# The experts' loop over six tiles written out for 39 tiles, with the expert codes of eight tiles each read ahead

### What is the reference?

```python
def reference(x, ctx, ...):
    x = x + xattn(layernorm(x), ctx, ctx, Wq, bq, Wk, bk, Wv, bv, Wo, bo)
    h = layernorm(x)
    ...
    logits = flat @ router_w.T + router_b
    topk_vals, topk_idx = jax.lax.top_k(logits, 2)
    topk_w = jax.nn.softmax(topk_vals, axis=-1)
    for e in range(8):
        cw = jnp.sum(jnp.where(topk_idx == e, topk_w, 0.0), axis=-1)
        y = gelu(flat @ w1[e].T + b1[e], approximate=False)      # 128 -> 512
        y = y @ w2[e].T + b2[e]                                  # 512 -> 128
        out = out + y * cw[:, None]
    return x + layernorm(out + h, ln_w, ln_b)
```

### What does the change do?

The loop over six steps becomes 39 + 5 steps written out, with constants where the loop's counter stood. The codes are read at fixed places: tiles 0, 8, 16, 24 and 31. TensorE and ScalarE read all five before step 0, VectorE the first before its last additions on `x1` and the others at steps 4, 12, 20 and 28. `GAP_FILL` goes from 36 to 24, and TensorE does three filling products (`CODE_FILL`) behind each of its five reads. SyncE and GpSimd are as before.

```diff
--- before.py
+++ after.py
@@ -51,7 +51,7 @@
             19: (12,), 20: (13,), 21: (14,), 22: (15,)}
 SLOT_AT = 408
 TOTAL_AT = SLOT_AT + 3 * EXPERTS
-GAP_FILL = 36
+GAP_FILL, CODE_FILL = 24, 3
 
 RESIDUALS = {2: (0, 1)} | {v: (2 * v - 4, 2 * v - 3) for v in range(3, 10)}
 SCALE = float(HD) ** -0.5
@@ -254,7 +254,7 @@
             nc, stack, x1, top, w_hi, w_lo, row_sb, col_sb, b1_sb, slot_rows, rows_out, y_rows, out,
             totals=psV[:, TOTAL_AT:TOTAL_AT + EXPERTS], totals_ps=slot_ps, last_top=top_i_ready,
             psX=psA, psH=[psG[:, g] for g in range(3)], psY=[psG[:, 3], psQ, psM],
-            w2=w_raw[:, EXPERTS:2 * EXPERTS], w2_in=wraw_in,
+            w2=w_raw[:, EXPERTS:2 * EXPERTS], w2_in=wraw_in, warm=warm,
             y_back=w_raw[:, 0:EXPERTS].rearrange("p e f -> p (e f)").rearrange("p (t i d) -> p t i d", i=2, d=D),
             weighted=x_sb, mixed=x_res, normed=blank[:].rearrange("p n c -> p (n c)")[:, 0:TOKENS]
             .rearrange("p (t d) -> p t d", d=D),
@@ -740,13 +740,15 @@
 
 
 def experts(nc, stack, x1, top, w_hi, w_lo, row_sb, col_sb, b1_sb, slot_rows, rows_out, y_rows, out, totals, totals_ps, last_top,
-            psX, psH, psY, w2, w2_in, y_back, weighted, mixed, normed, scaled):
+            psX, psH, psY, warm, w2, w2_in, y_back, weighted, mixed, normed, scaled):
 
 
     GROUP = 6
     OUT_LAG = 5
     CODED = 8
     CODES = SLOT_TILES - CODED + 1
+
+    CODE_AT = [min(k, CODES - 1) for k in range(0, SLOT_TILES, CODED)]
     def sb(name, shape, dt=F32):
         return stack.enter_context(nc.sbuf_tensor(name, shape, dt))
 
@@ -826,41 +828,20 @@
     result_ready = sem("result_ready")
     stored = sem("stored")
 
-    FIRST, LAST = 9, SLOT_TILES
-
-    def steps(engine, step, end):
-
-        for v in range(FIRST):
-            step(v, v, 0)
-        with engine.Fori(0, (LAST - FIRST) // GROUP) as i:
-            for k in range(GROUP):
-                step(i * GROUP + (FIRST + k), FIRST + k, i)
-        for v in range(LAST, end):
-            step(v, v, 0)
-
-    def runs(v0, lag):
-        return FIRST <= v0 < FIRST + GROUP or 0 <= v0 - lag < SLOT_TILES
-
-    def first_coded(v0):
-
-        first = v0 - (v0 - FIRST) % GROUP - OUT_LAG
-        return first if FIRST <= v0 < LAST else min(max(first, 0), CODES - 1)
-
-    def asks(v0):
-        return v0 == 0 or (v0 - FIRST) % GROUP == 0
-
-    def coded(engine, v, v0):
-
-        at = v - OUT_LAG if FIRST <= v0 < LAST else first_coded(v0)
-        return engine.value_load(e_code[0:1, bass.ds(at, 1)], min_val=0, max_val=E ** CODED - 1)
-
-    def expert_of(code, v0, lag):
-
-        return (code >> (3 * (v0 - lag - first_coded(v0)))) & (E - 1)
-
-    def uses(v0, lag, i):
-
-        return i * (GROUP // 3) + (v0 - lag) // 3
+    def steps(step, end):
+
+        for v in range(end):
+            step(v)
+
+    def runs(v, lag):
+        return 0 <= v - lag < SLOT_TILES
+
+    def code_of(engine, k):
+        return engine.value_load(e_code[0:1, CODE_AT[k]:CODE_AT[k] + 1], min_val=0, max_val=E ** CODED - 1)
+
+    def expert_of(codes, t):
+        k = min(t // CODED, len(CODE_AT) - 1)
+        return (codes[k] >> (3 * (t - CODE_AT[k]))) & (E - 1)
 
     out_t = out.rearrange("(t p) d -> p t d", p=P)
     y_t = y_rows[0:2 * TOKENS].rearrange("(t p i) d -> p t i d", p=P, i=2)
@@ -975,44 +956,44 @@
         all_before()
         chained(v_.tensor_tensor(wt[:, 1, :], wt[:, 0, :], ratio[:], ALU.mult))
         all_before()
+        dve.wait_ge(tab_ready, 1)
+        first_code = code_of(v_, 0)
         for k in range(BLOCKS):
             v_.tensor_tensor(x1[:, quad(k), :], x1[:, quad(k), :], ln_b.unsqueeze(1).to_broadcast([P, BT, D]),
                              ALU.add).then_inc(x1b_ready, 1)
-        dve.wait_ge(tab_ready, 1)
-
-        code = [0]
-
-        def step(v, v0, i):
-            if asks(v0):
-                code[0] = coded(v_, v, v0)
-            if runs(v0, 2):
-
-                r = (v0 - 2) % 3
+        expert_codes = [first_code]
+
+        def step(v):
+            if v % CODED == 4 and len(expert_codes) < len(CODE_AT):
+                expert_codes.append(code_of(v_, len(expert_codes)))
+            if runs(v, 2):
+
+                r = (v - 2) % 3
                 dve.wait_ge(xg_ps, v - 1)
                 v_.tensor_copy(xg_hi[r][:], psX[:, 0:P]).then_inc(xghi_ready, 1)
                 dve.wait_ge(xghi_ready, v - 1)
                 v_.tensor_tensor(xg_lo[r][:], psX[:, 0:P], xg_hi[r][:], ALU.subtract).then_inc(xg_ready, 1)
-            if runs(v0, 3):
-                xb = xg[(v0 - 3) % GROUP]
-                expert = expert_of(code[0], v0, 3)
+            if runs(v, 3):
+                xb = xg[(v - 3) % GROUP]
+                expert = expert_of(expert_codes, v - 3)
                 v_.tensor_tensor(xb, xb, b2_all.rearrange("p (e d) -> p e d", e=E)[:, bass.ds(expert, 1), :]
                                  .rearrange("p a d -> p (a d)"), ALU.add).then_inc(xb_ready, 1)
 
-                v_.tensor_tensor(dst[(v0 - 3) % GROUP][:], xg_row[(v0 - 3) % GROUP][:, D:ROW],
-                                 empty_row[:, bass.ds(v - 3, 1)], ALU.min).then_inc(dst_ready, 1)
-
-            if runs(v0, OUT_LAG):
-
-                r = (v0 - OUT_LAG) % 3
+                v_.tensor_tensor(dst[(v - 3) % GROUP][:], xg_row[(v - 3) % GROUP][:, D:ROW],
+                                 empty_row[:, v - 3:v - 2], ALU.min).then_inc(dst_ready, 1)
+
+            if runs(v, OUT_LAG):
+
+                r = (v - OUT_LAG) % 3
                 dve.wait_ge(xb_ready, v - (OUT_LAG - 1))
                 dve.wait_ge(y_ps, v - (OUT_LAG - 1))
-                if v0 >= OUT_LAG + 3:
-
-                    dve.wait_ge(y_out[r], uses(v0, OUT_LAG, i) * 16)
-                v_.tensor_tensor(y[r][:], psY[r][:, 0:D], xg[(v0 - OUT_LAG) % GROUP],
+                if v >= OUT_LAG + 3:
+
+                    dve.wait_ge(y_out[r], (v - OUT_LAG) // 3 * 16)
+                v_.tensor_tensor(y[r][:], psY[r][:, 0:D], xg[(v - OUT_LAG) % GROUP],
                                  ALU.add).then_inc(y_ready, 1)
 
-        steps(dve, step, SLOT_TILES + OUT_LAG)
+        steps(step, SLOT_TILES + OUT_LAG)
 
         def finish(k):
             if k == BLOCKS - 1:
@@ -1072,6 +1053,7 @@
         act.wait_ge(ratio_ready, 1)
         a.activation(table_load[:], gap[:, 0:1], ACT.Gelu)
         act.wait_ge(tab_ready, 1)
+        expert_codes = [code_of(a, k) for k in range(len(CODE_AT))]
 
         def normalise(k):
             act.wait_ge(onmr_ready, k + 1)
@@ -1080,19 +1062,15 @@
                                     scale=orstd[:, t:t + 1])
             last.then_inc(normed_ready, 1)
 
-        code = [0]
-
-        def step(v, v0, i):
-            if asks(v0):
-                code[0] = coded(a, v, v0)
-            if not runs(v0, 3):
+        def step(v):
+            if not runs(v, 3):
                 return
-            r = v0 % 3
-            expert = expert_of(code[0], v0, 3)
+            r = v % 3
+            expert = expert_of(expert_codes, v - 3)
             a.copy(b1_now[r][:], b1_sb[:, bass.ds(expert, 1), :].rearrange("p a c -> p (a c)")).then_inc(b1_ready, 1)
             act.wait_ge(b1_ready, v - 2)
             act.wait_ge(h_ps, v - 2)
-            if v0 >= OUT_LAG + 1:
+            if v >= OUT_LAG + 1:
 
                 act.wait_ge(y_ps, v - 5)
             for c in range(FC):
@@ -1100,7 +1078,7 @@
                                     bias=b1_now[r][:, c:c + 1])
             last.then_inc(gelu_ready, 1)
 
-        steps(act, step, SLOT_TILES + 3)
+        steps(step, SLOT_TILES + 3)
         for k in range(BLOCKS + 2):
             if k < BLOCKS:
                 act.wait_ge(back_in[k], 16)
@@ -1115,26 +1093,27 @@
         pe.wait_ge(tab_ready, 1)
         pe.wait_ge(w2_in, 16 * PAIRS)
 
-        code = [0]
-
-        def step(v, v0, i):
-            if asks(v0):
-                code[0] = coded(t_, v, v0)
-            if runs(v0, 2):
-
-                r = (v0 - 2) % 3
-                r = (v0 - 2) % GROUP
-                pe.wait_ge(xg_in[r], (i + (v0 - 2) // GROUP) * 16 + 16)
-                if v0 > 2:
+        expert_codes = []
+        for k in range(len(CODE_AT)):
+            expert_codes.append(code_of(t_, k))
+            for _ in range(CODE_FILL):
+                t_.matmul(psH[0], warm[:, 0:P], warm[:], start=True, stop=True)
+
+        def step(v):
+            if runs(v, 2):
+
+                r = (v - 2) % GROUP
+                pe.wait_ge(xg_in[r], (v - 2) // GROUP * 16 + 16)
+                if v > 2:
                     pe.wait_ge(xg_ready, v - 2)
                 t_.transpose(psX[:, 0:P], xg[r], id32).then_inc(xg_ps, 1)
-            if runs(v0, 3):
-
-                r = v0 % 3
-                expert = expert_of(code[0], v0, 3)
-                if v0 < FIRST or v0 >= LAST:
+            if runs(v, 3):
+
+                r = v % 3
+                expert = expert_of(expert_codes, v - 3)
+                if not runs(v, 2):
```

(14 more changed lines are left out.)

### What did one profiled run look like?

One profiled execution on the slowest core, in us unless ns is written; L12 is line 12 of the kernel. 1 busy time (PEld: TensorE's weight loads), 2 busy tenths in 40 slices (PEclk: granted clock), 3 DMA queues, 4 the chain that ended last, 5 costly groups with the idle time before them and its releaser, 6 DMA issues.

```text
span 246.9 us, 7350 instructions
## 1 busy us (share of the span) xinstructions
PE 189.4 (77%) x2159; PEld 148.9 (60%) x2160; DVE 164.2 (66%) x706; ACT 122.2 (49%) x401; POOL 123.5 (50%) x190
## 2 busy tenths in 40 slices
PE   7476988888987899868798979898989999850000
PEld 2355777676766778554345869787868779640000
DVE  3379899999997769766675535464545655410993
ACT  2245666676664456333304646455545646411851
POOL 4457566565877643757730334344344435360490
PEclk9759999999999569995589999999999999996555
DMA  5674999763324100110112112212121212105423
GB/s 155 191 236 185 362 356 361 293 244 129 88 77 139 35 12 24 45 33 21 58 35 64 44 44 67 65 53 75 45 64 43 75 53 64 45 33 193 158 60 110
DMA packets 21034, 27.37 MB, mean 111 GB/s; under 512 B 2848, under 2 KB 16416, under 8 KB 19984
## 3 DMA queue, kind: packets, MB, share of 16 engines
q1 hardware_dynamic: 18448, 22.23, 27.6%
q0 software_dynamic: 2272, 4.67, 5.7%
q10 hardware_dynamic: 288, 0.14, 0.4%
HBM read 12.40 MB, written 14.63 MB: 109 GB/s over the span
## 4 chain that ended last, share of the span: by engine, by line
PE 48%; DVE 32%; DMA 7%; issue 6%; POOL 4%; ACT 1%; SPq 1%; DVEq 0%; POOLq 0%; ACTq 0%
PE psQ L1156 6%; PE psG L1156 6%; DVE nmax L486 5%; PE psM L1156 5%; PE psG L1143 5%; DVE qbd L500 5%; DVE att L464 5%; PE psG L738 4%; PE psV L682 4%; PE psG L1145 3%; PE psG L1144 3%; DMA ctx<-ctxT 3%; POOL slot_rows L366 2%; PE psA L1130 2%; DVE x_res L1052 2%
## 5 line engine op out<-in xcount | busy, mean ns | idle before, releaser
L911 POOL DMA_INDIRECT y_rows<-y,dst x39 | 37.3, 957 | 58.8 <-DVE y L1012 54.3
L1099 ACT ACTIVATE h<-psG,b_now 128x128 f32<-128x128 f32 x156 | 44.6, 369 | 41.6 <-PE psG L1145 36.1
L366 POOL DMA_INDIRECT slot_rows<-xrow,pos x32 | 31.9, 997 | 8.5 <-issue 8.2
L682 PE MATMUL psV<-vbd,pT_all 128*128 128x136 f32 (+3 forms) x256 | 35.9, 294 | 0.0
L682 PEld LDWEIGHTS psV<-vbd,pT_all 128*128 128x128 f32 x256 | 33.7, 203 | 1.0
L1143 PE MATMUL psG<-xg_hi,w_hi 128*128 128x128 f16 x156 | 30.9, 222 | 0.2 <-issue 0.2
L1145 PE MATMUL psG<-xg_hi,w_lo 128*128 128x128 f16 x156 | 30.5, 219 | 0.0
L1144 PE MATMUL psG<-xg_lo,w_hi 128*128 128x128 f16 x156 | 30.5, 219 | 0.0
L486 DVE TENSOR_REDUCE nmax<-psG 128x16 f16<-128x1024 f32 x16 | 19.6, 1225 | 4.6 <-PE psG L622 4.1
L570 ACT ACTIVATE pT_all<-psG 128x1024 f32<-128x1024 f32 x16 | 16.4, 1024 | 9.0 <-PE psG L644 9.0
L500 DVE TENSOR_SCALAR qbd<-q_parts,cst 128x256 f16<-128x256 f16 x64 | 17.9, 374 | 0.6
(11 more groups left out here) (153 smaller groups left out, 444.0 us busy)
## 6 DMA issues: line engine op xcount, KB each, us to landing
slot_rows<-blank SPq DMA_DIRECT2D x8, 1032.0 KB, 5.9
w_raw<-w_ffn SPq DMA_DIRECT2D x16, 256.0 KB, 3.3
xg_row<-slot_rows SPq DMA_DIRECT2D x39, 64.5 KB, 1.8
w_raw<-y_rows SPq DMA_DIRECT2D x4, 512.0 KB, 5.5
x_sb<-x_rows SPq DMA_DIRECT2D x4, 256.0 KB, 3.4
ctx<-ctxT SPq DMA_DIRECT2D x16, 64.0 KB, 2.8
row_sb<-rows SPq DMA_DIRECT2D x1, 827.5 KB, 6.2
out<-x SPq DMA_DIRECT2D x3, 256.0 KB, 2.3
```

The costliest lines, as they stand in the source:

```text
L366: g.indirect_dma_start(slot_rows, bass.IndirectOffsetOnAxis(pos[:, t, i:i + 1], 0), xrow[:, t, i, :], None).then_inc(rows_out, 16)
L682: last = t_.matmul(psV[:, P + 34 * hp:P + 34 * upto].rearrange("p (h b c) -> p b h c", b=2, c=17), pT[s2][:, hp // 2, P * (hp % 2):P * (hp ...
L911: g.indirect_dma_start(y_rows, bass.IndirectOffsetOnAxis(dst[u % GROUP][:], 0), y[u % 3][:], None).then_inc(y_out[u % 3], 16)
L1099: last = a.activation(h[r][:, P * c:P * c + P], psH[r][:, P * c:P * c + P], ACT.Gelu, bias=b1_now[r][:, c:c + 1])
```

### How fast was the old version?

| | |
|---|---|
| time, median of 3 | 247.1 us (246.31 to 247.38) |
| profiled execution, its own time | 249.03 us |
| its span | 246.9 us, 7350 instructions |
| TensorE products busy | 189.4 us (77%) |
| VectorE busy | 164.2 us (66%) |
| ScalarE, GpSimd busy | 122.2 us (49%), 123.5 us (50%) |
| mean granted TensorE clock | 0.885 of full |
| granted clock, 130.5 to 214 us | 1.00 |
| TensorE busy, 154 to 166 us | 10.89 of 12.00 us |

### What happened to the run time?

Change in run time: -3.2%.

| | before | after |
|---|---|---|
| time, median | 247.24 us (246.31 to 247.81) | 239.23 us (238.95 to 239.48) |
| ratio after to before, 95% interval | | 0.9679 [0.9647, 0.9712] |
| profiled execution, its own time | 249.03 us | 239.48 us |
| span, instructions | 246.9 us, 7350 | 237.7 us, 7096 |
| first filling product starts | 120.4 us | 117.8 us |

A forecast was written before the change was run, and what follows sets the result against it. TensorE was taken to set the pace in the experts' stage, held by read and jump at each pass. The terms -8.8 + 1.5 and a few tenths gave about -7: 239.8 us, range 236.8 to 243.5.

The forecast's parts named there:

- price whole passes: Experts' loop on TensorE: steps behind the idle one are slow too; 143.55 to 157.16 is 13.61 us for six tiles, against 11.8.
- The stretch from tile 7 to tile 38 loses up to 8.8 us: Experts' stage: 31 steps in 69.5 us take 60.8 at 1.96 each, without read or jump in TensorE's way.
- a few tenths: Experts' stage: cost in us of new waits on row loads that lose their slack.
- The 1.96 us for a step: Experts' stage: a tile's time inside one pass of the loop, with TensorE's products back to back.
- The start gives back 1.5 us: Ahead of tile 0: three more fills (0.87 us) and five reads in a row make the first transpose about 1.5 us later.
- 0.29: Start on TensorE: us per filling product, from 36 in 10.40 us; 39 in all cost about 0.9 us more.
- The wait for tile 7's rows stays: Ahead of tile 7's start at 143.55 us: the wait for its rows remains after the change; no size given.
- Straight code might be supplied no faster than the step after a jump: 39 written-out steps: perhaps 2.4 us each, stretch 74.4 us, kernel near 253 us; slower was given 0.05.
- The sum, about -7: Whole kernel: -8.8 + 1.5 and a few tenths for new waits on row loads, about -7 us.

### Why was the prediction right, and where its steps missed?

**The outcome.** The prediction gave 239.8 us (236.8 to 243.5) and the kernel took 239.23, from 247.24. The main cause is the one that it named in kind: TensorE's sequencer was held at each pass of the loop, and no longer is. By size the read of the expert code is the larger part and the loop the smaller. It shows in the first three steps of a pass, from the one that reads the code on (means of four passes). They took 7.6 us in the kernel before. With the loop written out and every code still read where the loop had read it, they took 6.9 us, and 7.0 with only TensorE's reads there: 0.6 to 0.7 us a pass for the loop. With TensorE's reads ahead of the first step and a ring of eight row buffers they took 5.95: 1.0 us a pass for the read. Together that is 1.6 to 1.7 us a pass. The converse agrees: with each code read twice in the loop they took 8.3 us, 0.7 us for each further read.

Over whole passes the split is blurred by late rows. The five passes from tile 7 to tile 37 took 66.8 to 67.5 us before, 66.1 and 65.4 in the two written-out kernels with reads inside, 62.7 and 62.1 in the changed kernel, all with six buffers, and 59.3 with eight. Reads inside the steps together with eight buffers wasn't run.

**Why a read costs more than itself.** TensorE's sequencer issues its instructions ahead of the engine: with 36 fills in front of the five reads and none behind them, the first transpose still started right at the end of the fills. In the loop TensorE idles behind "issue" at the step of a read (0.66 us in the kernel before, 1.3 to 1.4 us with two reads), and the two steps behind still take 2.6 and 2.2 us instead of 1.9 to 2.0. Where only those reads were inside, the steps ran 2.23, 2.54, 2.19, 1.99 us. That these two steps are slow is measured; that it is the sequencer regaining its lead is how I read it, since the work it does on each tile's weight addresses wasn't varied alone. The prediction was right to price whole passes and not the idle time shown.

**Point by point.**

- *The stretch from tile 7 to tile 38 loses up to 8.8 us (69.5 to 60.8).* The mechanism was right, the size was not: it lost 4.9, to 64.7 us. The failed term is the price of new waits on row loads, put at "a few tenths"; it came to about 3 us. With six row buffers a tile's rows can only be asked for when the result six tiles back is done. Chain of waits of the changed kernel (start, us, what):

```profile
154.25 0.30 DVE y L993
154.57 0.28 SPq L856
154.87 0.15 SPq L856
155.28 2.70 DMA xg_row<-slot_rows
158.03 0.33 PE psA L1109
```

  The result is added at 154.25, SyncE reads an address, and this load takes 2.70 us where the median is 1.8. At the median it would have landed at about 157.1, and at 1.93 us for the step the tile was due at about 157.5: by that estimate the slack was 0.4 us. The transpose is 0.6 us late, and the next step takes 0.5 us more too. With eight buffers the 30 steps took 59.3 us, or 1.98 us each: late rows took back about 3 us (62.7 and 62.1 against 59.3) of what the change had freed. The 1.96 us for a step was right.
- *The start gives back 1.5 us (39 fills instead of 36, five reads in a row).* Wrong: it gave back nothing, 10.0 us from first fill to first transpose against 10.2. The reads run on the sequencer while TensorE works off fills issued before. The three further fills cost nothing either, which was in part luck: the 39 took 10.2 us and the 36 had taken 10.4, because the granted clock rose from 0.50 to 1.00 at about 121.0 us, 3.3 us behind the first fill, and not at 125.4 us, 5.0 us behind it. A fill takes 0.43 us at the lower level and 0.21 to 0.23 at the upper, so 0.29 was a mixture of both. With no fills behind the reads and 36 ahead, the first transpose still followed the last fill at once. The other bound of the start is SyncE, which reads its row addresses one behind another at 0.55 us each: two more of them, with eight buffers, delayed the first load by 1.2 us.
- *The wait for tile 7's rows stays.* Wrong in part: tile 0 to tile 7 took 12.9 us in the trace used, 12.4 and 12.5 in two more of the kernel before, 11.8 and 12.0 after. Some 0.5 us of the 1.1 was one slow load (3.70 us); the rest is about the size of a read and jump in the step to tile 7, which the prediction left out.
- *Straight code might be supplied no faster than the step after a jump (253 us).* It didn't happen: with eight row buffers every step of the straight code from tile 4 on took 1.7 to 2.2 us.
- *The sum, about -7.* The 239.8 us is 247.1 - 8.8 + 1.5, without the few tenths for late rows; with them it would be 240.1. The part of the kernel behind the first fill became 6.5 us shorter (126.0 to 126.5 us before, 119.7 to 119.9 after), so the sum came near by luck, as errors offset each other: 3.9 too much in the long stretch, against 1.5 of cost at the start that wasn't there and about 1 us in the first seven tiles that wasn't counted. The measured 8.0 us holds 1.5 more, from outside the steps that were priced.

**What stays open.** The medians differ by 8.0 us, 1.5 us more than that. The rest lies ahead of the fills, in the attention, whose code is the same. There the kernel before varies with where TensorE's granted clock falls: with 0.50 of full from 84 to 90 us the fills began at 120.4 us, with 1.00 at 116.3. The changed kernel began them at 117.4 and 117.8, and its eight timings lie within 1.0 us, those of the kernel before between 244.4 and 249.8. But the kernels that differ from it only behind that point began their fills anywhere from 117.7 us (TensorE's reads inside) to 121.3 (all reads inside), and the one without fills behind the reads took 237.3 to 241.6 us. So the early start is not shown to belong to the change. The changed kernel measured again had a ratio of 0.9724 [0.9613, 0.9835], and 6.5 of 247.2 us would be 0.974. Another 0.3 us lies outside the span (the time is 2.1 us longer than the span before, 1.8 after). Of the 8.0 us only 6.5 are explained by the part behind the first fill. What the two parts of a pass cost is shown; how much of the loop's share is the jump, and that the two slow steps behind a read are the sequencer catching up, is not.

### What carries over to other kernels?

- A read of a value into a register cost 0.55 us on SyncE and 0.7 to 1.0 us in TensorE's steps, and on TensorE it is seen only as "issue" in the idle time and as slower steps behind it. In a stage that TensorE paces at 2 us a step, take such reads out of the steps and put them behind work that is already queued; there they were free. The loop itself was worth 0.6 to 0.7 us a pass of six steps.
- When steps get faster, work out anew the slack of every ring of buffers. Here a third to a half of what the change freed came back as late rows, and two more buffers took that off the stage, but their address reads, done ahead one by one, then delayed the start.
- Compare the steps where the cost arises and not only whole stretches: with six buffers late rows hid much of what the loop had cost (0.1 to 0.4 us a pass over all five passes, 0.6 to 0.7 in the three steps).
- Price a stall over the steps behind it too, and compare two traces from a common point in front of the change: 2.7 of the 9.2 us between the first two spans lay ahead of it.

### What did the runs show of the hardware?

- Reads into registers: 0.55 us each on SyncE one behind another, 0.7 us for a further read in TensorE's loop, 1.0 us for the only one of a pass in straight code (6.9 to 7.0 us for three steps against 5.95), and nothing where fills were queued ahead of them.
- Identical code varied by over 4 us ahead of the stage (first fill at 116.3 to 120.4 us in three traces of one kernel), with the granted clock of one stretch of 6 us at 0.50 or at 1.00 and 56 or 98 products recorded in it.
- Row loads of 64.5 KB took 1.8 us in the median of every trace; the longest on the chains of waits took 3.70 us in the loop and 3.84 us in straight code (all reads inside).
